# Masks made on GpSimd and row sums as one VectorE reduction per group, in a two-layer graph kernel

## Chip, cores and metric

The kernel runs on one core of a Trainium2 chip. The metric is the device time of one execution in microseconds (us). TensorE is called PE, VectorE DVE, ScalarE ACT, GpSimd POOL, SyncE SP.

## What is computed

The input is x (8192 x 64) and a dense adjacency matrix adj (8192 x 8192, float32, almost all of it zero). Two graph layers follow each other. In short:

```python
h = relu(layernorm(x))
deg = sum(adj, axis=1)
x = x + concat(h, (adj @ h) / (deg + 1)) @ W.T
h = relu(layernorm(x))
support = h @ weight
mask = (adj != 0)
rank = cumsum(mask, axis=1)
k = min(rank[:, -1:], 100)
pos = rank - (rank[:, -1:] - k)
w = mask * where(pos > 0, 0.5 ** (k - pos), 0)
x = x + w @ support + bias
```

So each element of adj is needed three times: in the product with h, in the row sum deg, and as a 0/1 mask for the ranks.

## The kernel before

The output rows are cut into 8 strips of 1024. For a strip the 8192 columns of adj come transposed, as 64 tiles of 128 (partitions) x 1024 (the rows of the strip), from the last column to the first, in 16 groups of 4 tiles: 128 groups in all, called n here, of 2 MB each. A group lies in one of four slots of `adj`, 128 x 4096 float32. SP loads group n into slot n % 4 once the mask, the row sum and the product of group n - 4 are done (`load_block`, waits on `mask_ready`, `deg_added`, `l0_done`).

For each group, in the sweep over the strips:

- DVE writes the mask of the group as bf16 into one of two buffers of `mask` (`masks`, L855). It may begin when PE has done the ranks of the first tile of group n - 1, since that tile still reads the last tile of the buffer that is overwritten (`rank_done`, L854).
- DVE adds the group to `deg_acc`, 128 x 4096, element by element (`row_sums`, L867; the first group of a strip is copied, L864). In strip 0 PE itself sums the first two groups with a product with ones (L398). At the end of a strip `fold` (L876, L879) adds the four tiles of `deg_acc` to `deg_part`, 128 x 1024.
- PE computes, tile by tile, the running ranks in PSUM (`rank`, L376 and L379), the product adj @ h (`l0`, L402), and, for the last 0 to 3 blocks of four groups of a strip, the second layer directly (`l1_direct`, L500).
- ACT turns the ranks into codes (L602) and stores them in HBM, or into weights for the direct product (L613).

In the first groups of the next strip the end of a strip is worked off between the tiles. PE: `end_products` and `end_linear` (L450, L426) in group 0, `end_h1t` (L418) after the second tile of group 2, `end_support` and `end_partial` after its last tile. DVE: `x1_sum` and `x1_statistics` (L887 to L773), `h1_part` (L789 to L909), `residue` (L920, L924). The layer norm of the input is worked off in five pieces on DVE in strip 0 (`piece_statistics`, `piece_variance`, `piece_h`), interleaved with its masks and row sums, and `scale_weight` at the end of strip 0 needs a maximum over partitions from POOL (`partition_all_reduce`, L351). Behind the sweep, DVE and ACT decode the stored codes (L1004, L736) and PE multiplies them (L552). POOL makes constants at the start, that maximum, and issues output DMAs.

All orders are written out by hand, one instruction stream for each engine; each engine works its own strictly in that order.

Of the kernel before, what the change touches and what calls it, by code (L numbers as in the profile page):

```python
# [55 lines left out]
def build_program(nc, x_t, adj_t, w_t, weight, bias, out_t):  # L56
# [42 lines left out]
    with ExitStack() as ctx:  # L99
# [83 lines left out]
        deg_ready = sem("deg_ready")  # L183
# [46 lines left out]
        def _(sp):  # L230
# [6 lines left out]
            for q, (t0, t1) in enumerate(pieces):  # L237
                sp.dma_start(x_all[:, t0:t1, :], x_t[:, t0:t1, :]).then_inc(x_in[q], 16)
                if 1 <= q <= SLOTS:
                    sp.dma_start(adj[:, q - 1, :], adj_groups[q - 1]).then_inc(adj_in[q - 1], 16)  # L240
# [9 lines left out]
            def load_block(s, b):  # L250
                for g in range(SLOTS):
                    n = s * groups + b * SLOTS + g

                    wait(mask_ready, n - SLOTS + 1)
                    if not isinstance(n, int) or n >= SLOTS + PE_SUMS:
                        wait(deg_added, n - SLOTS + 1 - PE_SUMS)
                    wait(l0_done, n - SLOTS + 1)
                    sp.dma_start(adj[:, g, :], adj_groups[n]).then_inc(adj_in[g], 16)
# [57 lines left out]
        def _(pool):  # L316
# [33 lines left out]
            pool.wait_ge(wmax_part, 1)  # L350
            nc.gpsimd.partition_all_reduce(wm[:, 3:4], wm[:, 2:3], P, RMAX).then_inc(wmax_all, 1)  # L351
# [10 lines left out]
        def _(pe):  # L362
# [78 lines left out]
            def end_linear(s):  # L441

                pe.wait_ge(deg_ready, s)
# [315 lines left out]
        def _(dve):  # L759
# [87 lines left out]
            END_STEPS = 6 + LN_STEPS  # L847

            def masks(s, b, g, first, start):
                n = s * groups + b * SLOTS + g  # L850
                dve.wait_ge(adj_in[g], 16 * (s * blocks + b + 1))
                if not (first and start and g < 2):

                    dve.wait_ge(rank_done, 2 * GROUP * (n - 1) + 2)  # L854
                nc.vector.tensor_scalar(mask[:, g % 2].rearrange("p k i -> p (k i)"), adj[:, g, :], 0.0, None,  # L855
                                        ALU.not_equal).then_inc(mask_ready, 1)

            def row_sums(s, b, g, first, start):
                n = s * groups + b * SLOTS + g
                if start and g == (PE_SUMS if first else 0):  # L860
                    if not first:

                        dve.wait_ge(deg_ready, s)
                    nc.vector.tensor_copy(deg_acc[:], adj[:, g, :]).then_inc(deg_added, 1)  # L864
                else:
                    dve.wait_ge(deg_added, n - PE_SUMS)
                    nc.vector.tensor_tensor(deg_acc[:], deg_acc[:], adj[:, g, :], ALU.add).then_inc(deg_added, 1)  # L867
# [3 lines left out]

            def fold(s):

                dve.wait_ge(deg_added, s * groups - PE_SUMS)
                half = GROUP * STRIP // 2
                nc.vector.tensor_tensor(deg_acc[:, 0:half], deg_acc[:, 0:half], deg_acc[:, half:], ALU.add  # L876
                                        ).then_inc(dve_step, 1)
                dve.wait_ge(dve_step, base(s) + 1)
                nc.vector.tensor_tensor(deg_part[:], deg_acc[:, 0:STRIP], deg_acc[:, STRIP:half], ALU.add  # L879
                                        ).then_inc(deg_ready, 1)  # L880

            def x1_sum(s):

                own = x_all[:, bass.ds((s - 1) * TILES, TILES), :]
                at = base(s)
                dve.wait_ge(lin_done, s)
                nc.vector.tensor_scalar(st[:, 9, 0:TILES], deg_ps[:, 0:TILES], 1.0, None, ALU.add).then_inc(dve_step, 1)  # L887
                dve.wait_ge(dve_step, at + 2)
                nc.vector.reciprocal(st[:, 10, 0:TILES], st[:, 9, 0:TILES]).then_inc(dve_step, 1)
                dve.wait_ge(dve_step, at + 3)  # L890
                nc.vector.tensor_tensor(t_a[:], agg_ps[:].rearrange("p (t f) -> p t f", f=F), per_tile(10), ALU.mult
                                        ).then_inc(dve_step, 1)
                dve.wait_ge(dve_step, at + 4)
                nc.vector.tensor_tensor(t_b[:], t_a[:], lin_ps.rearrange("p (t f) -> p t f", f=F), ALU.add
                                        ).then_inc(dve_step, 1)
                dve.wait_ge(dve_step, at + 5)
                nc.vector.tensor_tensor(t_a[:], t_b[:], own, ALU.add).then_inc(dve_step, 1)

            def x1_statistics(s):
                dve.wait_ge(dve_step, base(s) + 6)  # L900
                statistics(t_a[:], t_b[:], t_c[:], TILES, base(s) + 6)

            def h1_part(s):

                root(TILES, base(s) + 6, s + len(pieces))
# [21 lines left out]
            def sweep_block(s, b, first, start):  # L927
                end = start and not first
                for g in range(SLOTS):
                    if end and g == 2:  # L930
                        x1_sum(s)
                        x1_statistics(s)
                    masks(s, b, g, first, start)
                    if end and g == 0:
                        fold(s)
                    if end and g == 2:
                        h1_part(s)
                    row_sums(s, b, g, first, start)
                    if end and g == 3:
                        residue(s)  # L940


            piece_statistics(0)
            piece_h(0)
            masks(0, 0, 0, True, True)
            piece_statistics(1)
            masks(0, 0, 1, True, True)
            piece_h(1)
            piece_statistics(2)
            masks(0, 0, 2, True, True)  # L950
            piece_variance(2)
            piece_h(2)
            masks(0, 0, 3, True, True)
            piece_statistics(3)
            row_sums(0, 0, 2, True, True)
            piece_variance(3)
            masks(0, 1, 0, True, False)
            piece_h(3)
            row_sums(0, 0, 3, True, True)
            masks(0, 1, 1, True, False)  # L960
            piece_statistics(4)
            row_sums(0, 1, 0, True, False)
            masks(0, 1, 2, True, False)
            piece_variance(4)
            row_sums(0, 1, 1, True, False)
            piece_h(4)
            masks(0, 1, 3, True, False)
            row_sums(0, 1, 2, True, False)
            row_sums(0, 1, 3, True, False)
            loop(dve, 2, blocks, lambda b: sweep_block(0, b, True, False))  # L970
            scale_weight(setup_done - 6)
            with dve.Fori(1, strips) as s:
                sweep_block(s, 0, False, True)
                loop(dve, 1, blocks, lambda b: sweep_block(s, b, False, False))
            fold(strips)
# [83 lines left out]
```

## Time and profile before

| | us |
|---|---|
| median of 3 runs (1238.17 to 1240.58) | 1239.87 |
| the profiled execution | 1240.22 |
| its span, first to last instruction | 1238.5 |
| sweep over the strips, from PE's first product to its last of strip 7 | 20.3 to 1076.5 |
| products of the stored codes and results | 1076.5 to 1238.5 |

The span is what the views of the trace divide up; 1.7 us lie around it. Busy shares are of the span. A row of the time-ordered view gives start, duration, engine, line, operation, output<-input, shapes, and in brackets how long the engine sat idle before it and what ended that.

### The profile page before, as it was taken

What the parts mean: (1) busy time and instruction counts of PE and PEld (TensorE: products, weight loads), DVE (VectorE), ACT (ScalarE), POOL (GpSimd) and SP (SyncE); (2) the same over time, 40 slices, a digit from 0 to 9 for tenths busy, and PEclk for the clock granted to TensorE, in tenths of its full rate; (3) what the DMA queues carried; (4) which work ended last, traced back from release to release, by engine and by line L of the source; (5) the groups of instructions that cost most, each with busy time, mean ns of one, the idle gap of its engine ahead of it and who ended that gap; (6) DMA issues with size and microseconds to landing.
All of it is one profiled execution on the core that took longest, in us unless ns stands there. A gap on an engine that the chain in (4) does not pass through costs nothing.

```text
span 1238.5 us, 22027 instructions
## 1 busy us (share of the span) xinstructions
PE 1204.3 (97%) x8146; PEld 551.3 (45%) x8146; DVE 1072.4 (87%) x577; ACT 703.3 (57%) x1174; POOL 17.2 (1%) x31
## 2 busy tenths in 40 slices
PE   3989999999999999999999999999999999999998
PEld 1534454445444544454444444444445444544443
DVE  5799989998998899889878997798778977898886
ACT  1655646665665566556555555455455555568885
POOL 2000000000000000000000000000000000000000
PEclk9999999999999999999999999999999999999999
DMA  8769978998896789768776896676667776368885
GB/s 343 272 261 408 374 271 339 375 376 319 337 375 259 288 340 382 285 261 340 295 255 244 324 341 239 246 280 264 248 235 272 273 256 231 110 224 309 291 308 175
DMA packets 44751, 359.94 MB, mean 291 GB/s; under 512 B 5568, under 2 KB 5568, under 8 KB 28288
## 3 DMA queue, kind: packets, MB, share of 16 engines
q1 hardware_dynamic: 32592, 314.98, 66.7%
q10 hardware_dynamic: 11520, 41.95, 10.9%
q0 software_dynamic: 560, 1.84, 0.4%
q8 instruction: 64, 1.05, 0.3%
q14 instruction: 15, 0.12, 0.0%
HBM read 312.61 MB, written 44.04 MB: 288 GB/s over the span
## 4 chain that ended last, share of the span: by engine, by line
PE 92%; DVE 4%; issue 2%; POOL 1%; DMA 1%; ACT 0%; ACTq 0%; SPq 0%; POOLq 0%; DVEq 0%
PE l L402 34%; PE rank_a L376 9%; PE rank_a L379 9%; PE rank_b L379 8%; PE rank_b L376 8%; PE part L500 7%; PE part L552 6%; PE rank_a L552 2%; PE rank_b L552 2%; PE tr L418 1%; PE sup L450 1%; DVE mask L855 1%; DVE deg_acc L867 1%; PE tr L426 1%; PE tr L478 1%
## 5 line engine op out<-in xcount | busy, mean ns | idle before, releaser
L402 PE MATMUL l<-adj,h_all 128*64 128x512 f32 x2048 | 528.6, 595 | 1.2 <-ACT neigh_t L627 1.2
L867 DVE TENSOR_TENSOR deg_acc<-deg_acc,adj 128x4096 f32<-128x4096 f32 x118 | 521.5, 4419 | 0.0
L855 DVE TENSOR_SCALAR mask<-adj 128x4096 bf16<-128x4096 f32 x128 | 293.3, 2291 | 87.3 <-PE rank_b L379 84.4
L602 ACT ACTIVATE code<-rank_a 128x512 uint8<-128x512 f32 x320 | 191.2, 597 | 277.2 <-PE rank_a L379 270.7
L613 ACT ACTIVATE w_direct<-rank_a 128x512 int16<-128x512 f32 x192 | 114.6, 597 | 203.3 <-PE rank_a L379 203.3
L379 PE MATMUL rank_a<-mask,here 128*64 128x512 bf16 x1024 | 197.9, 381 | 20.3 <-POOLq L349 20.3
L376 PE MATMUL rank_a<-mask,carry 128*64 128x512 bf16 x1008 | 195.4, 383 | 6.7 <-DVE mask L855 6.0
L379 PE MATMUL rank_b<-mask,here 128*64 128x512 bf16 x1024 | 197.5, 381 | 0.0
L376 PE MATMUL rank_b<-mask,carry 128*64 128x512 bf16 x1008 | 194.4, 381 | 0.0
L602 ACT ACTIVATE code<-rank_b 128x512 uint8<-128x512 f32 x320 | 189.8, 593 | 0.6 <-PE rank_b L379 0.5
L402 PEld LDWEIGHTS l<-adj,h_all 128*64 128x64 f32 x2048 | 145.9, 138 | 96.4 <-issue 9.4
L1004 DVE TENSOR_SCALAR adj<-adj 128x2560 int16<-128x2560 uint8 (+1 forms) x80 | 119.8, 1530 | 14.5 <-DMA adj<-codes 12.4
L736 ACT ACTIVATE adj<-adj 128x1536 int16<-128x1536 uint8 x76 | 110.4, 1479 | 25.2 <-DMA adj<-codes 15.0
L500 PE MATMUL part<-w_direct,support 128*64 128x512 bf16 x768 | 115.7, 379 | 0.0
L613 ACT ACTIVATE w_direct<-rank_b 128x512 int16<-128x512 f32 x192 | 113.7, 592 | 0.0
L379 PEld LDWEIGHTS rank_a<-mask,here 128*64 128x64 bf16 x1024 | 59.2, 110 | 121.2 <-issue 80.7
L376 PEld LDWEIGHTS rank_a<-mask,carry 128*64 128x64 bf16 x1008 | 59.1, 109 | 115.2 <-ACT code L602 66.0
L500 PEld LDWEIGHTS part<-w_direct,support 128*64 128x64 f16 x768 | 42.9, 108 | 127.8 <-ACT w_direct L613 124.0
L379 PEld LDWEIGHTS rank_b<-mask,here 128*64 128x64 bf16 x1024 | 59.2, 110 | 51.3 <-issue 0.9
L376 PEld LDWEIGHTS rank_b<-mask,carry 128*64 128x64 bf16 x1008 | 58.2, 110 | 52.8 <-ACT code L602 2.1
L552 PE MATMUL part<-adj,support 128*128 128x512 bf16 x320 | 70.4, 379 | 0.0
L552 PE MATMUL rank_a<-adj,support 128*128 128x512 bf16 x160 | 60.7, 379 | 1.9 <-DVE adj L1004 1.9
(103 smaller groups left out, 527.3 us busy)
## 6 DMA issues: line engine op xcount, KB each, us to landing
adj<-adj_t SPq DMA_DIRECT2D x128, 2048.0 KB, 8.7
codes<-code ACTq DMA_DIRECT2D x80, 512.0 KB, 6.3
adj<-codes SPq DMA_DIRECT2D x80, 512.0 KB, 4.6
h_strip<-h_all SPq DMA_DIRECT2D x8, 256.0 KB, 5.5
x_all<-x_t SPq DMA_DIRECT2D x3, 512.0 KB, 14.8
out_t<-t_a POOLq DMA_DIRECT2D x4, 256.0 KB, 5.3
out_t<-t_c POOLq DMA_DIRECT2D x3, 256.0 KB, 5.2
x_all<-x_t SPq DMA_DIRECT2D x2, 256.0 KB, 3.7
```

Of the source, the lines that this page charges most:

```text
L376: nc.tensor.matmul(rank_ps[c][rows, :], carry[:, rows], prev[:, cols], start=False, stop=True, skip_group_check=True)
L379: ins = nc.tensor.matmul(rank_ps[c][rows, :], here[:, rows], mask_at(g, k)[:, cols], start=start, stop=True, skip_group_check=True)
L402: ins = nc.tensor.matmul(l0_ps[F * c:F * c + F, :], h_all[:, tiles - 1 - (b * BLOCK_TILES + g * GROUP + k), :], adj[:, g, cols], start=sta ...
L418: ins = nc.tensor.matmul(tr_ps[:, in_pair(t)], nodes[:, t:t + 2, :].rearrange("p t f -> p (t f)"), ident[:], start=True, stop=True)
L500: ins = nc.tensor.matmul(part_ps[rows, cols], parts[:, rows], w_direct[:, k % 2, cols], start=opening, stop=True, skip_group_check=True)
L552: ins = nc.tensor.matmul(o_ps[s % 2][c], support_of(tile), w[:, k * STRIP + c * CHUNK:k * STRIP + (c + 1) * CHUNK], start=start and g == 0 ...
L602: nc.scalar.activation(code[:, g, k, c * CHUNK:(c + 1) * CHUNK], rank_ps[c][:], ACT.Relu).then_inc(relu_done, 1)
L613: nc.scalar.activation(w_direct[:, k % 2, c * CHUNK:(c + 1) * CHUNK].bitcast(I16), rank_ps[c][:], ACT.Relu, scale=CODE_UNIT).then_inc(relu ...
L736: nc.scalar.activation(adj[:, g, 2 * STRIP:4 * STRIP].bitcast(I16)[:, cols], adj[:, g, 0:STRIP].bitcast(U8)[:, cols], ACT.Copy, scale=CODE ...
L855: nc.vector.tensor_scalar(mask[:, g % 2].rearrange("p k i -> p (k i)"), adj[:, g, :], 0.0, None, ALU.not_equal).then_inc(mask_ready, 1)
L867: nc.vector.tensor_tensor(deg_acc[:], deg_acc[:], adj[:, g, :], ALU.add).then_inc(deg_added, 1)
L1004: nc.vector.tensor_scalar(adj[:, g, 2 * STRIP:4 * STRIP].bitcast(I16)[:, cols], adj[:, g, 0:STRIP].bitcast(U8)[:, cols], CODE_UNIT, None, ...
```

## The change

Masks go to POOL: one `tensor_scalar` a group, 128 x 4096, that compares with 0 and compares the result with 0 again. All 128 stand in POOL's stream behind the constants, and the maximum over partitions stands between mask 15 and mask 16. The row sum of a group becomes one DVE `tensor_reduce` over 5 x 1024 elements: the four tiles of the slot and, behind them, the running sum, which the reduction of the group before has written there. Its view has the five terms innermost, so that successive reads lie 4,096 bytes apart. The last reduction of a strip writes `deg_part`; `deg_acc`, `fold` and `deg_ready` go. DVE's loops are written out.

```diff
-        adj = sb("adj", [P, SLOTS, GROUP * STRIP], F32)
+        adj = sb("adj", [P, SLOTS, (GROUP + 1) * STRIP], F32)
-        deg_acc = sb("deg_acc", [P, GROUP * STRIP], F32)
...
-            pool.wait_ge(wmax_part, 1)
-            nc.gpsimd.partition_all_reduce(wm[:, 3:4], wm[:, 2:3], P, RMAX).then_inc(wmax_all, 1)
+
+            for n in range(strips * groups):
+                g = n % SLOTS
+                pool.wait_ge(adj_in[g], 16 * (n // SLOTS + 1))
+                if n >= 2:
+                    pool.wait_ge(rank_done, 2 * GROUP * (n - 1) + 2)
+                nc.gpsimd.tensor_scalar(mask[:, g % 2].rearrange("p k i -> p (k i)"), adj[:, g, 0:GROUP * STRIP], 0.0, 0.0,
+                                        ALU.is_equal, ALU.is_equal).then_inc(mask_ready, 1)
+                if n == groups - 1:
+                    pool.wait_ge(wmax_part, 1)
+                    nc.gpsimd.partition_all_reduce(wm[:, 3:4], wm[:, 2:3], P, RMAX).then_inc(wmax_all, 1)
...
-                pe.wait_ge(deg_ready, s)
+                pe.wait_ge(deg_added, s * groups - PE_SUMS)
...
+            def row_sums(n):
+                g = n % SLOTS
+                dve.wait_ge(adj_in[g], 16 * (n // SLOTS + 1))
+                start = n % groups == 0 or n == PE_SUMS
+                if n > PE_SUMS:
                     dve.wait_ge(deg_added, n - PE_SUMS)
+                terms = GROUP if start else GROUP + 1
+                out = deg_part[:] if n % groups == groups - 1 else adj[:, (g + 1) % SLOTS, GROUP * STRIP:]
+                nc.vector.tensor_reduce(out, adj[:, g, 0:terms * STRIP].rearrange("p (k c) -> p c k", k=terms),
+                                        AX_X, ALU.add).then_inc(deg_added, 1)
...
+            for s in range(1, strips):
+                for g in range(groups):
+                    if g == 1:
                         x1_sum(s)
                         x1_statistics(s)
+                    row_sums(s * groups + g)
+                    if g == 1:
                         h1_part(s)
+                    if g == 3:
                         residue(s)
```

POOL's stream at the end of strip 0 and the start of strip 1, in the changed kernel (ISA rows at L358 and L354 ahead of an operation set the engine up for it; L358 with `wm` is the maximum over partitions, the TENSOR_SCALAR rows are the masks of groups 14 to 18):

```order
L354 TENSOR_SCALAR mask<-adj 128x4096 [waits rank_done,adj_in2]
L354 TENSOR_SCALAR mask<-adj 128x4096 [waits rank_done,adj_in3]
L358 ISA
L358 ISA wm<-wm 128x1 [waits wmax_part]
L354 ISA
L354 TENSOR_SCALAR mask<-adj 128x4096 [waits rank_done,adj_in0]
L354 TENSOR_SCALAR mask<-adj 128x4096 [waits rank_done,adj_in1]
L354 TENSOR_SCALAR mask<-adj 128x4096 [waits rank_done,adj_in2]
```

Before, the maximum stood alone behind the constants, set up once. Now it stands between two masks, with one setting up ahead of it and one behind it.

DVE's stream at the start of a strip, before, from the fold of the strip behind it to the first step of `x1_sum` (an ISA row only carries a wait; L855 and L867 belong to group 1):

```order
L876 TENSOR_TENSOR deg_acc<-deg_acc 128x2048 [waits deg_added]
L878 ISA
L879 TENSOR_TENSOR deg_part<-deg_acc 128x1024 [waits dve_step]
L864 COPY deg_acc<-adj 128x4096 [waits deg_ready]
L854 ISA [waits adj_in1]
L855 TENSOR_SCALAR mask<-adj 128x4096 [waits rank_done]
L867 TENSOR_TENSOR deg_acc<-deg_acc,adj 128x4096 [waits deg_added]
L887 TENSOR_SCALAR st<-sup 128x8 [waits lin_done]
```

At the end of `x1_sum` and the statistics stood the mask of group 2, and behind it `h1_part`. In the changed kernel, from the end of the statistics on (L796 to L897 are `h1_part`, the L864 rows the row sums of groups 1, 2 and 3):

```order
L778 TENSOR_REDUCE st<-t_c 128x8 [waits dve_step]
L780 TENSOR_SCALAR st<-st 128x8 [waits dve_step]
L864 TENSOR_REDUCE adj<-adj 128x1024 [waits deg_added,adj_in1]
L796 RECIPROCAL st<-st 128x8 [waits std_ready]
L798 SCALAR_TENSOR_TENSOR st<-st 128x8 [waits dve_step]
L801 TENSOR_TENSOR st<-st 128x8 [waits dve_step]
L804 SCALAR_TENSOR_TENSOR st<-st 128x8 [waits dve_step]
L894 TENSOR_TENSOR t_c<-t_b,st 128x512 [waits dve_step]
L897 TENSOR_TENSOR t_b<-t_a,bias_bc 128x2x4x64 [waits h1_ready]
L864 TENSOR_REDUCE adj<-adj 128x1024 [waits deg_added,adj_in2]
L864 TENSOR_REDUCE adj<-adj 128x1024 [waits deg_added,adj_in3]
```

Fold, masks and `deg_acc` are gone. The row sum of group 1, ahead of `x1_sum` before, now stands where the mask of group 2 stood, between the statistics and `h1_part`, on which PE's transposes in group 2 wait.

## Rows read from the trace of the kernel before

**Rows 1.** The page's busy times: engine, us, share, instructions.

```profile
PE 1204.3 (97%) x8146; PEld 551.3 (45%) x8146; DVE 1072.4 (87%) x577; ACT 703.3 (57%) x1174; POOL 17.2 (1%) x31
```

**Rows 2.** Stretch: length, busy PE, PEld, DVE, ACT, POOL, clock, DMA share, GB/s.

```profile
20.30:151.20 130.90, 124.18 (x800) 56.08 (x802) 114.72 (x73) 73.49 (x137) 0.38 (x1) 0.97 0.84 325
151.20:275.10 123.90, 123.46 (x852) 56.97 (x848) 116.97 (x55) 72.89 (x136) 0.00 (x0) 0.99 0.90 342
275.10:401.90 126.80, 126.08 (x892) 57.53 (x894) 116.19 (x54) 72.96 (x136) 0.00 (x0) 1.00 0.86 324
...
935.90:1076.50 140.60, 140.60 (x1028) 64.65 (x1024) 118.11 (x55) 73.14 (x136) 0.00 (x0) 1.00 0.61 223
```

**Rows 3.** What PE waited for from 0 to 155 us: total, times, longest.

```profile
PE rank_a L379 <- POOLq L349: 20.3, 1, 20.3
PE rank_a L376 <- DVE mask L855: 6.0, 3, 2.8
```

**Rows 4.** DVE in order of time, two masks in a row in strip 1.

```profile
247.77 2.29 DVE L855 TENSOR_SCALAR mask<-adj 128x4096 bf16<-128x4096 f32 x1 [0.26 <-PE rank_b L379]
...
254.66 2.29 DVE L855 TENSOR_SCALAR mask<-adj 128x4096 bf16<-128x4096 f32 x1 [0.26 <-PE rank_b L379]
```

**Rows 5.** Groups of DVE instructions, reductions of two sizes: busy, mean ns of one.

```profile
L764 DVE TENSOR_REDUCE st<-t_a 128x8 f32<-128x512 f32 x8 | 5.5, 686 | 0.2
...
L764 DVE TENSOR_REDUCE st<-x_all 128x16 f32<-128x1024 f32 x3 | 3.6, 1211 | 0.0
```

**Rows 6.** Groups of POOL instructions, two sizes of one compare and select operation.

```profile
L326 POOL TENSOR_SCALAR_AFFINE_SELECT merge<-merge 128x64 f32<-128x64 f32 x2 | 0.5, 238 | 0.3
...
L326 POOL TENSOR_SCALAR_AFFINE_SELECT ident<-ident 128x128 f32<-128x128 f32 x1 | 0.3, 292 | 0.1
```

**Rows 7.** POOL's queue at L331: what sets POOL up for the first such operation.

```profile
L331 POOLq MODIFY_POOL_CONFIG  x2: 11/11/11, 1.0 to 1.1; - x2
```

**Rows 8.** POOL in order of time, near the start.

```profile
10.20 0.28 POOL L331 TENSOR_SCALAR_AFFINE_SELECT here<-here 128x128 bf16<-128x128 bf16 x1 [9.20 <-issue]
...
13.68 0.76 POOL L326 TENSOR_SCALAR_AFFINE_SELECT carry<-carry 128x128 bf16<-128x128 bf16 x1
```

**Rows 9.** DVE in order of time, beside them.

```profile
13.60 0.69 DVE L768 TENSOR_TENSOR support<-x_all,st 128x512 f32<-128x512 f32 x1
```

**Rows 10.** DVE's busy time from 4.0 to 144.3 us.

```profile
4.00:144.30 140.30, 120.59 (x83) 0.98 0.85 335
```

**Rows 11.** Groups of DVE instructions in that stretch.

```profile
L867 DVE TENSOR_TENSOR deg_acc<-deg_acc,adj 128x4096 f32<-128x4096 f32 x13 | 57.4, 4419 | 0.0
L855 DVE TENSOR_SCALAR mask<-adj 128x4096 bf16<-128x4096 f32 x16 | 36.6, 2289 | 8.0 <-PE rank_b L379 5.7 <-DMA adj<-adj_t 2.2
...
L864 DVE COPY deg_acc<-adj 128x4096 f32<-128x4096 f32 x1 | 2.3, 2285 | 0.0
...
L789 DVE RECIPROCAL st<-st 128x16 f32<-128x16 f32 (+1 forms) x5 | 1.2, 230 | 10.4 <-ACT st L643 10.4
```

**Rows 12.** DVE in order of time at the start of strip 2.

```profile
285.36 0.17 DVE L887 TENSOR_SCALAR st<-sup 128x8 f32<-128x8 f32 x1 [2.31 <-PE tr L426]
...
291.19 0.17 DVE L773 TENSOR_SCALAR st<-st 128x8 f32<-128x8 f32 x1
...
295.08 0.69 DVE L909 TENSOR_TENSOR t_b<-t_a,bias_bc 128x512 f32<-128x512 f32 x1
```

**Rows 13.** The chain that ended last, PE's transposes in group 2 of strip 2.

```profile
297.49 1.09 PE tr L418 x8
```

**Rows 14.** DVE in order of time at the end of the sweep.

```profile
1069.27 1.22 DVE L879 TENSOR_TENSOR deg_part<-deg_acc 128x1024 f32<-128x1024 f32 x1
1070.41 6.69 DVE L1004 TENSOR_SCALAR adj<-adj 128x4096 int16<-128x4096 uint8 x3
```

**Rows 15.** PE by stretches of 3 us, behind a wait of 2.2 us: busy, granted clock.

```profile
94.00:97.00 3.00, 3.00 (x14) 0.50 1.01 430
```

More of the change, by code:

```diff
@@ L257, in load_block @@
                     wait(l0_done, n - SLOTS + 1)
[L258 removed]
+                    sp.dma_start(adj[:, g, 0:GROUP * STRIP], adj_groups[n]).then_inc(adj_in[g], 16)
             load_block(0, 1)
@@ L844, in _ @@
             setup_done = len(pieces) * LN_STEPS - (len(pieces) - SQUARES_FROM) + 6
[L847 to L865, printed above, removed]
+            END_STEPS = 5 + LN_STEPS
+            def row_sums(n):
[3 more added lines that the diff above has]
+                if n > PE_SUMS:
                     dve.wait_ge(deg_added, n - PE_SUMS)
-                    nc.vector.tensor_tensor(deg_acc[:], deg_acc[:], adj[:, g, :], ALU.add).then_inc(deg_added, 1)
+                terms = GROUP if start else GROUP + 1
+                out = deg_part[:] if n % groups == groups - 1 else adj[:, (g + 1) % SLOTS, GROUP * STRIP:]
+                nc.vector.tensor_reduce(out, adj[:, g, 0:terms * STRIP].rearrange("p (k c) -> p c k", k=terms),
+                                        AX_X, ALU.add).then_inc(deg_added, 1)
             def base(s):
                 return setup_done + (s - 1) * END_STEPS
[L872 to L880, printed above, removed]
             def x1_sum(s):
@@ L925, in residue @@
                                       ).then_inc(own_done, 1)
[L927 to L930, printed above, removed]
+            piece_statistics(0)
+            piece_h(0)
+            piece_statistics(1)
+            piece_h(1)
+            piece_statistics(2)
+            row_sums(2)
+            piece_variance(2)
+            piece_h(2)
+            row_sums(3)
+            piece_statistics(3)
@@ L931, in sweep_block @@
+            row_sums(4)
+            piece_variance(3)
+            piece_h(3)
+            row_sums(5)
+            piece_statistics(4)
+            row_sums(6)
+            piece_variance(4)
+            piece_h(4)
+            for n in range(7, groups):
+                row_sums(n)
+            scale_weight(setup_done - 6)
+            for s in range(1, strips):
+                for g in range(groups):
+                    if g == 1:
                         x1_sum(s)
                         x1_statistics(s)
-                    masks(s, b, g, first, start)
@@ L934, in sweep_block @@
-                    if end and g == 0:
-                        fold(s)
-                    if end and g == 2:
+                    row_sums(s * groups + g)
+                    if g == 1:
                         h1_part(s)
-                    row_sums(s, b, g, first, start)
-                    if end and g == 3:
+                    if g == 3:
                         residue(s)
[L943 to L974, printed above, removed]
@@ L975, in _ @@
-            fold(strips)
             end_late = {3: x1_sum, 5: x1_statistics, 7: h1_part, 12: residue}
```

17 lines of the change are left out of this document (8 added, 9 removed).

## Prediction

> **What bounds the kernel now.** I read the busy times first, then busy time by stretch, what PE waited for, and DVE in order of time. PE is busy for 1204.3 us of 1238.5 [rows 1], and in strip 2 for 126.08 of 126.8 [rows 2]: from there on PE sets the pace. Its pace shows in DVE's masks, each released by PE's ranks: 247.77 to 254.66, so 6.89 us a group without direct products [rows 4]. In strip 7, with 12 direct groups, a strip takes 140.6 against 126.8 with 4 [rows 2]: 1.73 us for a direct group more, 8.62 in all. A strip with none, and no waits, would take 126.8 - 4 x 1.73 = 119.9. Only strips 0 and 1 are held up by DVE: strip 1 takes 123.9 with DVE busy for 116.97 [rows 2], and PE waited 6.0 us for masks in strip 0 [rows 3]. So an easier life for DVE has little to win. What matters is whether the new instructions keep under PE's 6.89 us.
>
> **The row sum.** Before, DVE spends 4.4 on a sum and 2.3 on a mask [rows 11]; now one reduction reads 5,120 elements (4,096 in the first group of a strip). Contiguous reductions give 1211 - 686 = 525 ns for 512 elements, 1.025 ns each [rows 5], so the lower end is 0.69 + 4608 x 0.001025 = 5.4 us. But every read of the new one lies 4,096 bytes from the last, and no DVE row here reads like that. For an upper end I take the largest factor that DVE's access to memory makes in these rows: 4,096 elements take 2289 ns where the second port helps and 4419 where it carries another operand [rows 11], near a factor of two. A hop that costs as much again gives 10.8. Between these I take 9.0, two thirds of the way up: nothing in the new view lets two neighbours come in one read, which is what contiguous rows always have, while the write stays contiguous.
>
> The Trainium skill ("Vector Engine (DVE) Microarchitecture Reference", section 5.2) measured a source that hops 4 KiB at every element at 1.73 ns per column against 1.05 contiguous; by that figure, as an estimate, a reduction takes 8.9 us and the sum below hardly changes. The same section reports a one-source op alternating between two regions at the full rate, by which it would be 5.4 and the first rival below holds. No row here decides between them.
>
> **The mask.** POOL's compare and select takes 238 ns for 64 and 292 for 128 elements [rows 6], 0.84 ns each, so 4,096 take 3.6 us: the lower end. All of a short one, 0.28 us for 128 elements [rows 8], scaled up, gives the upper end of 9.0. Two comparisons should lie between one and two passes of 3.5; I take 5. A mask may start when the first tile of the group before is ranked, about 0.9 us into it, so it has 6.0 us in a plain group before PE waits, 7.7 in a direct one. At 5 it is hidden.
>
> **The shared port.** A select that takes 0.28 us took 0.76 from 13.68 to 14.44 [rows 8], while DVE ran an operation with two SBUF inputs from 13.60 to 14.29 [rows 9]. I read this as POOL held up until DVE was through, and expect the reverse too: a two-input DVE step waits out a mask that runs. The reduction has one input, so it should not. In the end of a strip two steps meet a mask; with half a mask each that would be 5, of which I take 3 us a strip for DVE (nothing if the reverse does not hold, 10 if both wait for whole masks). In strip 0 five pieces of the layer norm meet one each, about 9 in all.
>
> **Setting up POOL.** POOL was set up at 1.0 us [rows 7] and the first select ran at 10.20 after 9.20 idle [rows 8]. In the new stream such a step stands on each side of the maximum over partitions, and both now lie in the path of mask 16. I take 9.2 for each (lower end nothing, if only the first is dear).
>
> **The sum, by DVE.** With 9.0 us, DVE needs more than PE, so I follow DVE.
> - Strip 0. DVE was busy for 120.59 from 4.0 to 144.3 [rows 10], of which sums 57.4 + 2.3 and masks 36.6 [rows 11]; 24.3 of layer norm stays. Sums now: 7.2 + 13 x 9.0 = 124.2. With the start at 4.0, the 10.4 of waits for ACT's roots [rows 11] and 9 for masks, they end at 172. PE's start can slip by up to a mask (it stood at 20.3 behind POOL's constants [rows 3], and mask 0 now follows them), hidden under this.
> - POOL's turn. `scale_weight` lets POOL go at about 172.7; maximum 0.4, set up 9.2, mask 5, then three tiles on PE (5.2) with its end products, about 2 and 5, give the linear part at 199.5. DVE is at `x1_sum` by 172 + 2 + 7.2 = 181.2 and waits 18.
> - Strips 1 to 7. Each: 7.2 + 15 x 9.0 = 142.2 of sums, `x1_sum` and statistics 285.36 to 291.36, 6.0, `h1_part` 2.2 (it ends at 295.77) [rows 12], residue 1.3, ports 3: 154.7, above PE's 119.9 to 140.6. Seven are 1083.
> - End: 172 + 2 + 1083 + 18 = 1275. Before, the same point was 1069.27 + 1.22 = 1070.5 [rows 14]. The tail then had its first three decodes, 6.69 us, ready ahead of PE's last group at 1076.5; now the first, some 2.3, stands behind the row sum, so the tail starts at 1277 against 1078. That is 199 later, and the folds saved (3.5 us each) are in it.
>
> 1240.2 of the profiled execution, which stands 0.3 above the median, plus 199 is **1439**. PE will idle some 2 us in most groups. After such a wait its granted clock was 0.50 for 3 us [rows 15], the lower of its two levels (1.2 GHz); that lengthens a PE group by at most 2 or so, which fits in the idle time of plain groups, so nothing is added.
>
> **Rivals.**
> 1. *The reduction runs at the contiguous rate* and PE stays the bound. For it: every reduction of the trace does [rows 5]. Then DVE's strip is 4.3 + 15 x 5.4 + 12.5 = 98. Cost: mask 15 to mask 16 is 9.2 + 0.4 + 9.2 + 5 = 23.8 behind an end 5.9 into group 14, while PE wants it at 13.8: 16 us. Then each strip's end: before, `h1_part` gave h1 at 295.04 (a step of 0.69 ahead of 295.08 [rows 12]) and PE took it at 297.49 [rows 13], 2.4 to spare; the row sum in place of the mask adds 3.1, masks in progress about 3.6, so PE waits 4.3, seven times 30. Strips 0 and 1 give back about 10. 1240 + 16 + 30 - 10 = **1276**; with 3.6 us masks and free ports 1258.
> 2. *The mask becomes the bound.* A group then takes the mask plus 1.0. At 8 us, 128 x 9.0 + 7 x 9.8 of ends + 20 of set-up + 20 of start is 1261 against 1076.5, so 1425; DVE's two-input steps then wait for masks of 8, two or three times a strip, about 12 x 7 more: **1500**. It decides from 6.0 us on with fast reductions, from 8 on with slow ones. The Trainium skill ("GPSIMD Engine Reference", sections 3.1 and 7) has elementwise bodies from 1.03 cycles per element and compare bodies at 2.03 unless unrolled, which as an estimate is 3.5 to 6.9 us. Against: the select ran at the better of these rates [rows 6].
> 3. *DVE's relief counts and nothing else does: faster.* Strip 0 took 130.9 [rows 2], where PE's 16 x 6.89, its 6.9 of opening sums and 2.4 of slow clock at the start make 119.5; strip 1 could fall from 123.9 to 119.9. That is 15 us: **1225**. It decides where a reduction stays under 6.0 us and the two set-ups together under 13.8 - 0.9 - 3.6 - 0.4 - 3.6 = 5.3 instead of 18.4, and the ends meet no mask. Against: 9.20 idle [rows 8] and the port rows.
>
> **Chances.** Forecast 0.47; first rival 0.25; second 0.20; third, with anything else not slower, 0.08. The range takes in the first rival from 1258 and the second up to 1510. Within the forecast alone it is 1400 (free ports, quick set-up) to 1460, and 1550 if a hop costs the full factor. A measurement tells about 0.2% from no change: faster 0.06, same 0.02, slower 0.92.
>
> **What would show it.** Right: L864 reductions near 9 us, DVE busy over 95% in the sweep, strips 1 to 7 all near 155 us whatever their direct groups, PE waiting for slots and for DVE; masks near 5 us; a gap of about 19 us on POOL around the maximum, and PE idle at the start of strip 1. Wrong: reductions of 5.4 us with strips still 120 to 145 long (first rival), PE released by POOL's masks in every group (second), or mask 16 close behind mask 15 (third).

## The result, and the profile after

| | before | after |
|---|---|---|
| median, us | 1239.02 (1235.58 to 1240.58, 4 runs) | 2320.38 (2319.69 to 2322.47, 4 runs) |
| ratio, 95% interval | | 1.874 (1.870 to 1.878) |
| span of the profiled execution | 1238.5 | 2318.6 |

The direction was forecast, and the size not: 1439 us stood in the forecast, 2320 was measured, and the range ended at 1510. The page's busy times and its chain come first. [rows 1] had PE at 97% and POOL at 1%; now POOL is the busiest, and its masks are 59% of the chain that ended last. PE's share fell although its work is the same.

```profile
PE 1471.7 (63%) x8130; PEld 621.7 (27%) x8146; DVE 1535.3 (66%) x433; ACT 718.3 (31%) x1174; POOL 1802.9 (78%) x159
...
POOL mask L354 59%; DVE adj L864 4%; PE rank_a L383 3%; PE l L409 3%; DVE st L798 3%; PE rank_a L386 3%; PE part L559 3%; PE rank_b L386 3%; PE rank_b L383 2%; PE rank_b L559 1%; PE tr L425 1%; DVE t_c L788 1%; PE rank_a L559 1%; DVE st L773 1%; DMA adj<-adj_t 1%
```

The groups of POOL and DVE instructions give the two new prices (busy us, mean ns of one, then the idle time ahead).

```profile
L354 POOL TENSOR_SCALAR mask<-adj 128x4096 bf16<-128x4096 f32 x128 | 1789.7, 13982 | 342.5 <-PE rank_b L386 324.1
...
L864 DVE TENSOR_REDUCE adj<-adj 128x1024 f32<-128x5120 f32 x110 | 992.0, 9018 | 223.1 <-DMA adj<-adj_t 218.3
```

A mask takes 13.98 us, not 5 and not within the bounds of 3.6 to 9.0. The reduction of 5,120 elements takes 9.02 where 9.0 stood. The strips by stretch, cut at the masks of groups 0, 16, 32, 112 and behind 127 (length, busy PE, PEld, DVE, ACT, POOL, clock, DMA share, GB/s), answer to [rows 2]:

```profile
10.10:292.30 282.20, 153.75 (x797) 60.70 (x798) 209.54 (x61) 75.95 (x137) 224.35 (x18) 0.78 0.45 172
292.30:558.60 266.30, 148.81 (x810) 62.60 (x812) 169.94 (x36) 70.69 (x128) 223.59 (x17) 0.77 0.41 154
558.60:823.70 265.10, 158.73 (x882) 66.13 (x880) 169.01 (x35) 74.94 (x136) 223.64 (x16) 0.80 0.41 154
1882.80:2145.80 263.00, 172.60 (x1016) 73.02 (x1012) 172.79 (x37) 74.10 (x134) 223.71 (x16) 0.82 0.33 119
```

Strips 1 to 7 are alike, whatever their number of direct groups: something that is the same in each sets them. That pattern was forecast as DVE's signature, and it is here POOL's: 16 masks of 13.98 us are 223.7 of the 265. DVE is at 64 to 66% in these strips, not 95%. The chain that ended last, between two masks of strip 3, shows the group (start, duration, what):

```profile
990.98 13.98 POOL mask L354
1004.97 0.04 issue
1005.01 0.64 PE rank_a L383 x2
1005.65 0.43 PE rank_a L386 x2
1006.08 0.43 PE rank_b L383 x2
1006.50 0.44 PE rank_b L386 x2
...
1007.09 13.98 POOL mask L354
```

Mask, ranks of the first tile, next mask: POOL and PE take turns, 1007.09 - 990.98 = 16.11 us a group. The turn-over is 2.13 us. At the higher clock the same four ranks stand 0.21 us apart (994.31, 994.52, 994.74, 994.95 in the last tile of the group before), which made the "about 0.9" of the forecast; here PE has just waited 7 us, and its stretch runs at the lower of its two levels, 1.2 GHz (length, busy PE, clock):

```profile
1005.00:1008.00 3.00, 2.99 (x12) 0.50 0.21 87
```

Where the granted clock was 1.00, as from 587.8 to 589.2, the same four ranks and the hand-over took 1.27 us. Over the sweep POOL waited 324 of its 342.5 us of idle time for PE, 124 times: 92 of them took the 2.1 us above, 15 at the starts of the strips 1.3, and the rest are longer, most of them at the starts of the strips too: in strip 2 POOL is idle for 10.29 us between the masks of 606.13 and 630.39. Behind that gap is the port. POOL's masks and DVE in order of time there:

```profile
589.10 14.06 POOL L354 TENSOR_SCALAR mask<-adj 128x4096 bf16<-128x4096 f32 x1 [1.27 <-PE rank_b L386]
606.13 13.97 POOL L354 TENSOR_SCALAR mask<-adj 128x4096 bf16<-128x4096 f32 x1 [2.98 <-PE rank_b L386]
```
```profile
590.08 13.10 DVE L780 TENSOR_SCALAR st<-st 128x8 f32<-128x8 f32 x1
...
609.60 7.93 DVE L798 SCALAR_TENSOR_TENSOR st<-st 128x8 f32<-128x8 f32 x1
...
617.97 0.69 DVE L894 TENSOR_TENSOR t_c<-t_b,st 128x512 f32<-128x512 f32 x1
```

Two steps on 8 elements a partition, of 0.17 us where no mask runs, lasted 13.10 and 7.93. The first, with one input, ended at 603.18 with the mask of 589.10. The second, with two inputs, ended at 617.53, 2.6 us before the mask of 606.13 did, and the two-input step of 617.97 took its usual 0.69 beside the end of that mask. So `h1_part` came late and PE waited for it. PE's waits in the whole span (us, times, longest), where [rows 3] had 6.0 us for masks:

```profile
PE rank_a L383 <- POOL mask L354: 575.2, 98, 12.0
PE rank_a L383 <- ACT code L609: 93.4, 10, 11.4
PE tr L425 <- DVE t_c L894: 64.5, 7, 9.5
PE rank_a L386 <- POOL mask L354: 60.2, 7, 24.7
```

The two set-ups around the maximum, in POOL's order of time (in brackets the idle time ahead and what ended it):

```profile
264.45 13.97 POOL L354 TENSOR_SCALAR mask<-adj 128x4096 bf16<-128x4096 f32 x1 [2.13 <-PE rank_b L386]
284.37 0.38 POOL L358 PARTITION_ALL_REDUCE wm<-wm  x1 [5.95 <-PE rank_b L386]
292.29 14.02 POOL L354 TENSOR_SCALAR mask<-adj 128x4096 bf16<-128x4096 f32 x1 [7.55 <-issue]
```

5.95 and 7.55 us, against 9.2 for each in the forecast. DVE had the operand of the maximum ready at 243.6, so neither is a wait for it. In a kernel of 16 us a group they are a small matter.

### The profile page after: what moved, and what is told of

Same layout as the page of the kernel before. It is cut to its first block, busy times and chain, and to the rows that moved or that the text cites. A ratio compares the mean times of both kernels' runs of the same rounds, so it can differ in the third digit from the quotient of the medians.

```text
span 2318.6 us, 21867 instructions
## 1 busy us (share of the span) xinstructions
PE 1471.7 (63%) x8130; PEld 621.7 (27%) x8146; DVE 1535.3 (66%) x433; ACT 718.3 (31%) x1174; POOL 1802.9 (78%) x159
## 4 chain that ended last, share of the span: by engine, by line
POOL 59%; PE 23%; DVE 12%; issue 5%; DMA 1%; ACT 0%; SPq 0%; POOLq 0%; DVEq 0%; ACTq 0%
POOL mask L354 59%; DVE adj L864 4%; PE rank_a L383 3%; PE l L409 3%; DVE st L798 3%; PE rank_a L386 3%; PE part L559 3%; PE rank_b L386 3%; PE rank_b L383 2%; PE rank_b L559 1%; PE tr L425 1%; DVE t_c L788 1%; PE rank_a L559 1%; DVE st L773 1%; DMA adj<-adj_t 1%
## 5 line engine op out<-in xcount | busy, mean ns | idle before, releaser
L354 POOL TENSOR_SCALAR mask<-adj 128x4096 bf16<-128x4096 f32 x128 | 1789.7, 13982 | 342.5 <-PE rank_b L386 324.1
L864 DVE TENSOR_REDUCE adj<-adj 128x1024 f32<-128x5120 f32 (+1 forms) x118 | 1050.5, 8902 | 264.1 <-DMA adj<-adj_t 259.3
L383 PE MATMUL rank_a<-mask,carry 128*64 128x512 bf16 x1008 | 238.6, 468 | 697.1 <-POOL mask L354 575.2
L409 PE MATMUL l<-adj,h_all 128*64 128x512 f32 x2048 | 629.5, 699 | 0.0
L386 PE MATMUL rank_a<-mask,here 128*64 128x512 bf16 x1024 | 240.1, 463 | 78.3 <-POOL mask L354 60.2
L386 PE MATMUL rank_b<-mask,here 128*64 128x512 bf16 x1024 | 232.1, 448 | 0.0
L383 PE MATMUL rank_b<-mask,carry 128*64 128x512 bf16 x1008 | 231.3, 453 | 0.0
L409 PEld LDWEIGHTS l<-adj,h_all 128*64 128x64 f32 x2048 | 171.8, 162 | 130.1 <-issue 66.5
L507 PE MATMUL part<-w_direct,support 128*64 128x512 bf16 x768 | 129.1, 419 | 0.0
L864 DVE TENSOR_REDUCE deg_part<-adj 128x1024 f32<-128x5120 f32 x8 | 72.8, 9102 | 55.4 <-DMA adj<-adj_t 55.4
```

The lines of the kernel that those rows point to most:

```text
L354: nc.gpsimd.tensor_scalar(mask[:, g % 2].rearrange("p k i -> p (k i)"), adj[:, g, 0:GROUP * STRIP], 0.0, 0.0, ALU.is_equal, ALU.is_equal). ...
L383: nc.tensor.matmul(rank_ps[c][rows, :], carry[:, rows], prev[:, cols], start=False, stop=True, skip_group_check=True)
L386: ins = nc.tensor.matmul(rank_ps[c][rows, :], here[:, rows], mask_at(g, k)[:, cols], start=start, stop=True, skip_group_check=True)
L409: ins = nc.tensor.matmul(l0_ps[F * c:F * c + F, :], h_all[:, tiles - 1 - (b * BLOCK_TILES + g * GROUP + k), :], adj[:, g, cols], start=sta ...
L507: ins = nc.tensor.matmul(part_ps[rows, cols], parts[:, rows], w_direct[:, k % 2, cols], start=opening, stop=True, skip_group_check=True)
L864: nc.vector.tensor_reduce(out, adj[:, g, 0:terms * STRIP].rearrange("p (k c) -> p c k", k=terms), AX_X, ALU.add).then_inc(deg_added, 1)
```

## The experiments

Two theories stood at the start. **A**: the whole rise is the price of POOL's mask (rival 2 of the prediction), and all other terms of the sum hold. **B**: the two engines hold each other up through the port, and masks and reductions together are dearer than each alone. And one question: what in the mask is dear? A time below without a range is of one execution.

**The prices by themselves.** A kernel that only repeats single instructions, each waited for.

```diff
+ step(nc.gpsimd.tensor_scalar(eq_eq[:], a, 0.0, 0.0, ALU.is_equal, ALU.is_equal))
+ step(nc.gpsimd.tensor_scalar(gt_one[:], a, 0.0, None, ALU.is_gt))
+ step(nc.gpsimd.tensor_scalar(mul_one[:], a, 32.0, None, ALU.mult))
+ step(nc.gpsimd.tensor_scalar(mul_min[:], a, 32.0, 1.0, ALU.mult, ALU.min))
+ step(nc.gpsimd.tensor_copy(copied[:], a))
...
+ (hop5, adj[:, 0:5 * STRIP].rearrange("p (k c) -> p c k", k=5)),
+ (near5, adj[:, 0:5 * STRIP].rearrange("p (c k) -> p c k", k=5)),
+ (hop2, adj[:, 0:2 * STRIP].rearrange("p (k c) -> p c k", k=2)),
```

> Computes none of the layers: it runs single instructions on one slot of adj, four of each kind, GpSimd first with VectorE idle, then VectorE with GpSimd idle, then both. Theory (each comparison costs its own pass of 1.7 ns per element): two comparisons 14.0 us, one comparison 7.0 us whichever it is, two comparisons on 1,024 elements 3.5 us, the same with float32 output 14.0. Rival (a fixed price of the instruction, whatever it computes): every form with 4,096 elements takes 14 us, a copy too. Reductions: five terms 4,096 bytes apart 9.0 us, five side by side 5.4; if only the power of two matters, the form with terms 4,128 bytes apart is near 5.4, if every hop does, near 9. Beside a GpSimd mask: the reduction unchanged at 9.0, the two-input sum and the short tensor_scalar held until the mask ends, some 13 us.

Its groups of instructions by shape (busy, mean ns of one):

```profile
L96 POOL TENSOR_SCALAR busy<-adj 128x4096 bf16<-128x4096 f32 x6 | 83.8, 13972 | 132.9 <-DVE hop L106 132.5
L89 POOL TENSOR_SCALAR eq_f<-adj 128x4096 f32<-128x4096 f32 x4 | 55.9, 13974 | 0.3
L87 POOL TENSOR_SCALAR mul_min<-adj 128x4096 bf16<-128x4096 f32 x4 | 55.9, 13968 | 0.3
L85 POOL TENSOR_SCALAR mul_one<-adj 128x4096 bf16<-128x4096 f32 x4 | 42.2, 10538 | 0.3
...
L83 POOL TENSOR_SCALAR gt_one<-adj 128x4096 bf16<-128x4096 f32 x4 | 42.1, 10532 | 0.3
L106 DVE TENSOR_REDUCE odd<-adj 128x1024 f32<-128x5120 f32 x4 | 36.9, 9219 | 0.1
L106 DVE TENSOR_REDUCE hop<-adj 128x1024 f32<-128x5120 f32 x4 | 35.2, 8792 | 345.6 <-POOL eq_short L93 345.5
L106 DVE TENSOR_REDUCE hop<-adj 128x1024 f32<-128x4096 f32 x4 | 28.3, 7085 | 0.1
L106 DVE TENSOR_REDUCE near<-adj 128x1024 f32<-128x5120 f32 x4 | 21.9, 5486 | 0.1
L106 DVE TENSOR_REDUCE beside<-adj 128x1024 f32<-128x5120 f32 x2 | 17.7, 8853 | 14.3 <-POOL busy L96 14.2
...
L91 POOL CAST copied<-adj 128x4096 bf16<-128x4096 f32 x4 | 14.4, 3599 | 0.3
L127 DVE TENSOR_SCALAR beside_ts<-other 128x8 f32<-128x8 f32 x1 | 14.0, 13973 | 15.5 <-POOL busy L96 15.5
...
L106 DVE TENSOR_REDUCE hop<-adj 128x1024 f32<-128x2048 f32 x4 | 9.2, 2308 | 0.1
```

The `busy` row is the mask itself, two comparisons. Read the POOL rows first. With two operations 13.97 us, with one 10.53 (7.0 was expected), and a comparison costs no more than a multiplication; with two comparisons the output's type (bf16 or float32) makes no difference. So the second operation is worth 13.97 - 10.53 = 3.44 us for 4,096 elements; if the first costs as much, 10.53 - 3.44 = 7.1 us are there beside them, an estimate, as no `tensor_scalar` without an operation was run. A plain copy takes 3.60, so it is not a fixed price of any instruction on POOL. The lower bound of the forecast was the price of a copy, and a `tensor_scalar` on POOL is another matter: 3.4 ns an element where the affine select had 0.84 [rows 6]. The Trainium skill ("GPSIMD Engine Reference", section 4.1) calls POOL's one-input elementwise work "roughly line-rate": the copy, at 0.88 ns an element, bears that out; one multiplication, at 2.57, and the mask, at 3.41, do not.

Then DVE. Five terms 4,096 bytes apart take 8.79 us, neighbours 5.49, and a step of 4,128 bytes 9.22. Two terms (2,048 elements) take 2.31, 1.13 ns an element with the fixed part in it, and four terms (4,096) take 7.09, which is 1.73: hopping between two places is free, between four or five it is not. The Trainium skill ("Vector Engine (DVE) Microarchitecture Reference", section 5.2) has 1.73 ns for a source that hops 4 KiB at every element, and the full rate for a read that alternates between two regions 16 KiB apart; 8.79 us for 5,120 elements is 1.72, so the trace agrees with the first, and with the second for regions 4 KiB apart. Last the port: beside a mask of POOL the reduction takes 8.85, as alone, while a `tensor_scalar` on 8 elements lasts the mask's whole 13.97 (0.17 when it is over).

**One comparison instead of two.**

```diff
- adj[:, g, 0:GROUP * STRIP], 0.0, 0.0, ALU.is_equal, ALU.is_equal
+ adj[:, g, 0:GROUP * STRIP], 0.0, None, ALU.is_gt
```

> The changed kernel with one comparison (greater than 0) in the mask, the same mask for this adj. Theory (price per comparison): mask 7.0 us, so that VectorE's reductions of 9.0 and the masks' 7 + 2 are about level, strips of 155 to 165 us and 1440 to 1500 in all. Rival (fixed price of the instruction): mask 14 us and 2320 in all.

1871.12 us, with masks of 10.54. Both expectations missed the time, as the price table explains (one comparison less takes off a quarter of the mask, neither a half nor nothing). Its masks:

```profile
L354 POOL TENSOR_SCALAR mask<-adj 128x4096 bf16<-128x4096 f32 x128 | 1348.8, 10538 | 334.1 <-PE rank_b L386 309.6 <-DMA adj<-adj_t 14.3 <-issue 10.2
```

The saving is 449 us for 128 x 3.44 = 440: the time follows the masks' price one for one, which is theory A.

**A quarter of the mask.** Only the first tile of a group is masked, at 3.64 us; the masks of the other three stay zero.

```diff
+ link(nc.gpsimd.memset(mask[:, :, 1:GROUP, :], 0.0))
...
- nc.gpsimd.tensor_scalar(mask[:, g % 2].rearrange("p k i -> p (k i)"), adj[:, g, 0:GROUP * STRIP], 0.0, 0.0,
+ nc.gpsimd.tensor_scalar(mask[:, g % 2, 0, :], adj[:, g, 0:STRIP], 0.0, 0.0,
```

> The changed kernel, in which GpSimd masks only the first of the four tiles of a group, the other three masks being zeros set once: the layer-1 weights are left wrong, the amount of work on all other engines stays. Theory (the prediction's sum is right but for the size of the mask): mask 3.5 us, VectorE sets the pace with reductions of 9.0, strips of about 153 us, 1420 to 1440 in all. Rival (something else in the changed order costs as well, such as the slot waits or the lower clock): above 1500.

1440.40 us. With a mask that hides, the forecast's own sum comes out: 1439. Its page and two points of time:

```profile
PE 1261.5 (88%) x8146; PEld 596.9 (41%) x8146; DVE 1359.1 (94%) x433; ACT 705.9 (49%) x1174; POOL 484.1 (34%) x160
```
```profile
171.33 0.38 POOL L359 PARTITION_ALL_REDUCE wm<-wm  x1 [22.30 <-DVE wm L842]
182.17 3.67 POOL L355 TENSOR_SCALAR mask<-adj 128x1024 bf16<-128x1024 f32 x1 [10.47 <-issue]
```
```profile
199.59 0.17 DVE L876 TENSOR_SCALAR st<-sup 128x8 f32<-128x8 f32 x1 [20.01 <-PE tr L434]
```

The maximum stood at 172.7 in the forecast and stands at 171.33; the linear part of strip 1 at 199.5 and at 199.59; DVE's wait for it 18 and 20.01. Between their first row sums strips 2 to 6 took 153.7 to 154.7 us, whatever their direct groups; 154.7 stood in the forecast. The set-up ahead of the maximum costs nothing here (POOL does it while it waits 22.30 us for DVE), and the one behind it 10.47; the forecast's sum had only the second in it, at 9.2. The mask's two shapes, 3.64 here against 13.98, are the whole difference of 880 us.

**A reduction over neighbours**, with the masks of the change.

```diff
- adj[:, g, 0:terms * STRIP].rearrange("p (k c) -> p c k", k=terms)
+ adj[:, g, 0:terms * STRIP].rearrange("p (c k) -> p c k", k=terms)
```

> The changed kernel, the reduction reading five neighbouring elements for each output in place of five that lie 4,096 bytes apart: deg is left wrong. Theory (GpSimd sets the pace, the reduction is hidden): reduction 5.4 us, total within 2 per cent of 2320, 2270 to 2325. Rival (the reductions share the pace, by holding slots or the end of a strip): below 2250.

2320.68 us, the same as the change, with reductions of 5.48 and DVE at 49% instead of 66%. The kernel adds other elements than the reference does, with the same number of them.

```profile
L354 POOL TENSOR_SCALAR mask<-adj 128x4096 bf16<-128x4096 f32 x128 | 1789.5, 13980 | 343.2 <-PE rank_b L386 323.4 <-DMA adj<-adj_t 12.8 <-issue 7.1
```
```profile
L864 DVE TENSOR_REDUCE adj<-adj 128x1024 f32<-128x5120 f32 x110 | 603.2, 5484 | 535.0 <-DMA adj<-adj_t 531.8
```

3.5 us less in each of 118 reductions are worth nothing: the row sum is hidden altogether. Theory B is left without its main ground, since the mask's 13.98 us did not move either.

**The row sum alone.** Masks stay on DVE in the order of before (2.30 us each), and the sum is the change's.

```diff
+ def masks(n):
...
+     nc.vector.tensor_scalar(mask[:, g % 2].rearrange("p k i -> p (k i)"), adj[:, g, 0:GROUP * STRIP], 0.0, None,
+                             ALU.not_equal).then_inc(mask_ready, 1)
```

> The reduction alone: masks stay on VectorE in the order of before, row sums are the 5,120-element reduction. Theory (VectorE's stream is the sum of its durations): 9.0 + 2.2 a group, strips of 187 us, strip 0 about 200, sweep to 1510, 1670 to 1690 in all. Rival (reads that hop are cheaper when no GpSimd mask runs, as 8.8 against 9.0 hints): still above 1640. Against both stands the change as it was made, 2320: if the mask is the cause, this one must lie far below it.

1678.28 us, as expected, DVE at 97%. On its own the hopping reduction costs 439 us.

**The masks alone.** The kernel before, with only the masks moved to POOL; row sums stay additions of two inputs.

```diff
- nc.vector.tensor_scalar(mask[:, g % 2].rearrange("p k i -> p (k i)"), adj[:, g, :], 0.0, None,
-                         ALU.not_equal).then_inc(mask_ready, 1)
+ nc.gpsimd.tensor_scalar(mask[:, g % 2].rearrange("p k i -> p (k i)"), adj[:, g, :], 0.0, 0.0,
+                         ALU.is_equal, ALU.is_equal).then_inc(mask_ready, 1)
```

> The masks alone: masks on GpSimd with two comparisons, row sums as before, an addition of deg_acc and adj with two SBUF inputs. Theory (such an addition and a mask exclude each other for their whole length): each group takes mask 14.0 + addition 4.4, less what of the addition fits in the 2 us between masks, 16.4 to 18.4, and 2350 to 2650 in all. Rival (no exclusion): the addition is hidden under the mask and the total is that of the change, 2320 or less.

2481.22 us, worse than with the change's sum. POOL and DVE in order of time:

```profile
1010.06 17.85 POOL L355 TENSOR_SCALAR mask<-adj 128x4096 bf16<-128x4096 f32 x1 [2.13 <-PE rank_b L387]
...
1026.20 4.42 DVE L870 TENSOR_TENSOR deg_acc<-deg_acc,adj 128x4096 f32<-128x4096 f32 x1 [12.12 <-DMA adj<-adj_t]
...
1030.04 14.41 POOL L355 TENSOR_SCALAR mask<-adj 128x4096 bf16<-128x4096 f32 x1 [2.13 <-PE rank_b L387]
```

The mask at 1030.04 met only the last 0.6 us of the addition of 1026.20 and took 14.41; others took 17.84, which is 13.97 and most of an addition. The mean is 15.65, and the additions' 8.13 instead of 4.42. So the port works both ways: who comes second waits. 128 x (15.65 - 13.98) = 214 us are added by it, and the time is 161 us longer than with the change's sum. Theory B's mechanism exists, but the reduction of the change is what avoids it. The wait does not always last to the other's end: the addition of 1026.20 took its usual 4.42, though the mask of 1010.06 ran until 1027.91. The Trainium skill ("SBUF — State Buffer", "Who interferes with whom") calls it an exclusive lock, which the one that issues first has for its whole instruction; the rows agree but for these last 2 us or so of a mask.

**A mask at the price of a copy**, with the change's reduction, and then with neighbours. The masks then hold the values of adj, not 0 and 1.

```diff
- nc.gpsimd.tensor_scalar(mask[:, g % 2].rearrange("p k i -> p (k i)"), adj[:, g, 0:GROUP * STRIP], 0.0, 0.0,
-                         ALU.is_equal, ALU.is_equal).then_inc(mask_ready, 1)
+ nc.gpsimd.tensor_copy(mask[:, g % 2].rearrange("p k i -> p (k i)"), adj[:, g, 0:GROUP * STRIP]).then_inc(mask_ready, 1)
```

> The changed kernel with a GpSimd copy from float32 to bf16 in place of the comparisons, 3.6 us by the run of single instructions: the masks hold the values of adj and the ranks are left wrong. Theory (only the length of the mask made the difference): 1425 to 1445, as with a quarter of the mask, VectorE busy over 95 per cent of the sweep. Rival (a mask on a quarter of the columns spared something else too): above 1480.

1453.43 us, a little above what was expected, though the masks are as short as in the quarter. DVE was busy for 22.6 us more than there (1381.7 against 1359.1): its small steps waited longer on the port (L772 took 1.20 us in the mean, the same step 0.53 with the quarter, alone 0.17), and 110 reductions took 9.17 instead of 9.11.

Now with the diff on the neighbours of above as well:

> Both prices at the good end: a GpSimd copy of 3.6 us as mask (ranks left wrong) and the reduction over neighbours of 5.4 us (deg left wrong). The prediction's first rival: TensorE sets the pace, 13 us lost at the change of what GpSimd is set up for, 3 to 4 us at each of seven strip ends, 1258 to 1275. Its third rival: 1225, faster than before.

1277.53 us (1275.01 to 1278.87), 1.031 times the time before (1.029 to 1.033). It is 2.5 us above what was expected. It is rival 1 with both favourable prices; that rival had been worked out at 1276 with masks of 5, and at 1258 with masks of 3.6 and free ports. PE's waits:

```profile
PE rank_a L385 <- POOL mask L354: 20.0, 1, 20.0
PE tr L424 <- DVE t_c L893: 16.7, 7, 2.4
PE rank_a L382 <- ACT code L608: 9.9, 9, 2.2
PE rank_a L382 <- POOL mask L354: 6.4, 1, 6.4
PE rank_a L385 <- issue: 2.5, 1, 2.5
```

The last row is PE's idle time at the maximum, ahead of its product of 155.29: 2.5 us where rival 1 had 16. The copy needs no set-up behind the maximum: its first one of strip 1 started at 151.53 where the maximum had started at 151.28. The wait of 6.4 is another, at 94.48 in strip 0, behind a mask that had itself waited for its load. The seven waits for `h1_part` are of 2.4 us, but the strips lengthened by more, as PE waited for ACT's codes too and ran at the lower clock behind some waits: from the linear step of strip 1 to that behind strip 7 they took 950.4 us (169.22 to 1119.65), 918.9 before (164.10 to 1083.03), so 4.5 each, 31.5 in all, where rival 1 had 30. Up to the first of these points the kernel is 5.1 us behind; 16 less the 10 that strips 0 and 1 should give back made 6. So the total agreed partly by luck: the 16 was too large, and the 10 did not come.

**`h1_part` ahead of the row sum of group 1**, otherwise as in the last kernel.

```diff
-                    row_sums(s * groups + g)
                     if g == 1:
                         h1_part(s)
+                    row_sums(s * groups + g)
```

> Like copy_near (the mask is a plain copy, the row sum reads neighbours; so the mask is not one and the sums add other elements), but at the start of a strip h1_part stands ahead of the row sum of group 1. In copy_near this row sum took 5.49 us between the statistics and h1_part, and PE waited 16.7 us, seven times, for h1_part. Theory, that these 16.7 us are the price of the place in which the change put the row sum, and nothing else takes their turn: they go, and the time is 1277.5 - 16.7 = 1261, with 1258 to 1266. Rival, that PE gets the time back elsewhere (ACT's codes, for which it waited 9.9 us, or the row sum of group 1 that now ends later and holds up the slot): 1272 to 1280.

1268.33 us (1266.1 to 1270.46), between the two expectations. PE's waits for `h1_part` are gone, and those for ACT's codes grew from 9.9 to 21.7:

```profile
PE rank_a L382 <- ACT code L608: 21.7, 15, 2.2
PE rank_a L385 <- POOL mask L354: 20.1, 1, 20.1
```

Some 9 us of the 16.7 are won. Most of the rest went to ACT: 13 of the 15 waits for its codes are in the first third of a strip behind strip 0. It is still 2.5% over the kernel before.

**Neighbours in the row sum, masks on DVE**: the kernel with the row sum alone, and its view changed.

```diff
- rearrange("p (k c) -> p c k", k=terms)
+ rearrange("p (c k) -> p c k", k=terms)
```

> Masks stay on DVE in the order of the kernel before; the row sum is one reduction over neighbours (it adds other elements than the reference). It asks what the one-instruction sum is worth at its best rate. A group costs DVE 5.48 + 2.30 = 7.78 us against 4.42 + 2.29 = 6.71 before, and the folds (3.5 us a strip) go: per strip 15 x 1.06 + (4.3 - 2.3) - 3.5 = 14.4 us more on DVE. Strips with no or few direct groups need 119.9 to 127 us on PE and had 117 to 119 of DVE before, now some 131: they become DVE's. Theory: strips 0 to 7 take about 145, 136, 136, 136, 137, 138, 140, 142, so 1290 to 1315 us. Rival, that PE hides it (its 8.62 us of a direct group covers 7.78): 1245 to 1265.

1276.99 us, 13 below the one and 12 above the other. DVE is busy for 1182.7 us, 110 more than before (115 were expected), and PE waited 27.9 us for masks in 38 groups:

```profile
PE rank_a L375 <- DVE mask L853: 27.9, 38, 6.1
```

The expectation took strips of 136 us where DVE's own work is 131, and these 5 us are not there: strips 1 to 3 took 130 to 132. What follows stands: even at its best rate the one instruction (5.48) is dearer than the addition (4.42), as it takes 1.07 ns for each of its 5,120 elements, and the addition 1.08 for each of its 4,096 pairs. The folds it saves, 3.5 us a strip, do not pay for that.

## Why the prediction was wrong

- **What bounds the kernel before.** Right: PE from strip 2 on, so that DVE's relief has little to give. With copies as masks and neighbours in the sum DVE is at 73%, and the time, 1277.53 us, is still not below that of before.
- **The row sum.** Right: 9.0 forecast, 9.02 for the 110 of 5,120 elements, 7.31 for those of 4,096 (7.2 forecast). In the changed kernel it does not count; with the masks on DVE it costs 439 us.
- **The mask.** This step failed, and with it "At 5 it is hidden"; where the mask does hide, the sum comes out (1440.40 us for 1439). It was taken at 5 us between 3.6 and 9.0, and is 13.98. Both bounds came from another instruction of the same engine, the compare and select of 64 and 128 elements [rows 6, 8], and the upper one assumed that all of the short one's time grows with its length. Nothing in those rows held what a `tensor_scalar` on POOL costs an element, so neither end was a bound. At 13.98 POOL sets the pace, and DVE's reductions, whose pace the forecast followed, are the hidden ones. The text had the mechanism as rival 2, with its chance of 0.20 and "128 x 9.0" for a mask of 8; put 13.98 in it and the sweep ends at 128 x 14.98 + 69 + 40 = 2026, against 2145.8 measured.
- **The turn-over.** It is most of the 119 us that are left there: 1.0 us was taken for the first tile's ranks, and 2.13 is measured in 92 turns, 92 x 1.13 = 104 us. The forecast let the lower clock lengthen a PE group "by at most 2 or so, which fits in the idle time of plain groups". That holds where DVE sets the pace, as the kernel with a quarter of the mask shows, and is wrong where the first tile's ranks stand between two masks, as they do here.
- **The port.** The direction was right both ways. But not only two-input steps wait: a `tensor_scalar` on 8 elements does too, for 13.61 us at 323.26 in strip 1; `tensor_reduce` does not. Each strip had the two long waits of the forecast, of 18 to 21 us together beside masks of 14, and in strips 1, 2, 4, 5 and 7 one of the two is such a `tensor_scalar`.
- **Setting up.** 9.2 for each was near the middle of what the kernels show. Ahead of the maximum it was 5.95 us here, 8.28 with one comparison and 8.17 with copies and neighbours, and hidden where POOL waited for DVE; behind it 7.55, 10.19 with one comparison, 10.47 with the quarter, and nothing ahead of a copy. The text said that both lie in the path of mask 16, and its sum for DVE had only one; rival 1 had both.
- **The sum.** With a hidden mask the points in strips 0 and 1 agree within 2.1 us, and so do the strips. The forecast's arithmetic was sound for the case that DVE sets the pace, and the price that decides whether it does was not.
- **What would show it wrong** was named rightly: PE released by POOL's masks, 98 + 7 times.

What stays open: why a `tensor_scalar` on POOL with one operation takes 10.53 us where a copy takes 3.60, and why ACT's codes come late 15 times once `h1_part` is early. No version here beats the kernel before: with a copy in the place of the mask and the cheapest row sum it is 2.5% slower, and none of the masks tried on POOL was as quick as a copy.

## What to carry to other kernels

Two rows of one engine do not price a third instruction of it: when the range of an unknown price straddles the point from which it decides (here 3.6 to 9.0 around 6 to 8 us), that price deserves the widest range, and the case beyond the point more than a fifth of the chance. When work is moved to an idle engine, ask how long one unit of it takes there against the pace of the loop, not how idle the engine is; with two buffers and a hand-over, this loop ran at that time plus the turn-over, and the turn-over was paid at PE's lower clock once PE had to wait. And an engine that was freed (DVE, 87% to 66%) gave nothing back, since it was not the bound.

## What the runs showed of the hardware

- POOL, 128 x 4096 float32: copy to bf16 3.60 us, `tensor_scalar` with one operation 10.53 (comparison or multiplication), with two 13.97 (two comparisons, or a multiplication and a minimum; two comparisons with bf16 or float32 out).
- DVE, sum over the innermost axis, 5,120 elements: neighbours 5.49 us, hops of 4,096 bytes 8.79, of 4,128 bytes 9.22; over four terms (4,096 elements) 7.09; over two (2,048 elements) 2.31, without a penalty.
- A `tensor_scalar` of 8 elements a partition on DVE, 0.17 us, lasted 13.97 beside a mask of POOL; a reduction of 5,120 lost nothing (8.85 against 8.79). Two-input steps got through some 2 us before a mask of two comparisons ended: one at 617.53 beside a mask that ran until 620.10, an addition at 1026.20 beside one that ran until 1027.91.
- PE at a granted clock of 0.50 behind the waits for masks: 2.13 us for a turn-over that took 1.27 at 1.00, 0.81 as the mean granted clock of the whole span, and PE's busy time up from 1204.3 to 1471.7 us for the same products.
